# Count products placed between a tile's filter products and its edge sums on TensorE

## The diff under test

The count products of a tile, with their wait, move ahead of the tile's sums and the sums' wait. The increment of summed moves from the last count product to the last of the sums, which now ends the tile.

```diff
                 def high(n, left, right):
-                    add(psA[SW:P, C * n:C * (n + 1)], left, right)
+                    return add(psA[SW:P, C * n:C * (n + 1)], left, right)
 
                 low(0, prod[:, r, 0, :])
                 high(0, hot[:, p, j, :], prod[:, r, 2, :])
                 for i in range(3):
                     low(1 + i, prod[:, r, 3 + i, :])
-                    high(1 + i, shot[:, p, j, 1 + i, :], prod[:, r, 1, :])
+                    last = high(1 + i, shot[:, p, j, 1 + i, :], prod[:, r, 1, :])
+                last.then_inc(summed, 1)
 
             def counts(p, q, j):
                 dhot = node[:, q, j, D:ROW].bitcast(BF16)
                 add(psN[:, 0, :], khot[:, p, j, :], dhot[:, 0:D])
-                add(psN[:, 1, 0:HALF - D], khot[:, p, j, :], dhot[:, D:HALF]).then_inc(summed, 1)
+                add(psN[:, 1, 0:HALF - D], khot[:, p, j, :], dhot[:, D:HALF])
...
                     pe.wait_ge(prod_done, t + 2)
 
+                    pe.wait_ge(counts_flushed[u % 2], UN // 2 * i + u // 2 + 1)
+                    counts(p, q, j)
                     pe.wait_ge(flushed[u % 2], UN // 2 * i + u // 2 + 1)
                     sums(p, j, u % 2)
-                    pe.wait_ge(counts_flushed[u % 2], UN // 2 * i + u // 2 + 1)
-                    counts(p, q, j)
```

## What the kernel has to compute

```python
# layer 1, per edge: filter W from 20 attributes, times the source node's features
h = shifted_softplus(f_ij @ Wf1 + bf1)
W = (h @ Wf2 + bf2) * rcut_ij[:, None]
m_s = s2 * W[:, :2 * F]
m_v = (v2.reshape(e, 2 * F, 3) * W[:, 2 * F:4 * F, None]).reshape(e, 6 * F)
...
agg = jax.ops.segment_sum(x_ij, idx_i, num_segments=n)
# layer 2: a sum over the same edges, which the kernel does with a matrix of counts
msg = h[s] * norm[:, None]
out = jax.ops.segment_sum(msg, d, num_segments=n)
```

## Where the time went without the edit

| what | value |
|---|---|
| time, median of 3 | 834.11 us |
| profiled execution, its own time | 834.24 us |
| span of its trace | 832.5 us |
| granted TensorE clock, mean | 0.961 |
| TensorE matmul busy | 680.9 us (82%) |
| VectorE busy | 607.3 us (73%) |
| ScalarE busy | 520.4 us (63%) |
| GpSimd busy | 418.8 us (50%) |
| TensorE busy from 240 to 400 us | 153.35 of 160 us, clock 1.00 |
| VectorE busy from 240 to 400 us | 141.96 of 160 us |
| ScalarE busy from 240 to 400 us | 127.27 of 160 us |

### One profiled run, no edit

One profiled execution on the slowest core, in us unless ns is written; L12 is line 12 of the kernel. 1 busy time (PEld: TensorE's weight loads), 2 busy tenths in 40 slices (PEclk: granted clock), 3 DMA queues, 4 the chain that ended last, 5 costly groups with the idle time before them and its releaser, 6 DMA issues. The chain is left out here.

```text
span 832.5 us, 19534 instructions
## 1 busy us (share of the span) xinstructions
PE 680.9 (82%) x5495; PEld 499.3 (60%) x5572; DVE 607.3 (73%) x1698; ACT 520.4 (63%) x1457; POOL 418.8 (50%) x462
## 2 busy tenths in 40 slices
PE   0155375329999999999999999999999988999998
PEld 0045364227777677777677676777777766684433
DVE  1892386138898888989898888898888878876003
ACT  0255389247878787788777777878778756271120
POOL 1220064656777767776677776776777713400000
PEclk9998699559999999999999999999999999999999
DMA  7524100055454546454545545454645946400003
GB/s 173 170 79 156 77 15 1 15 184 174 147 163 157 162 157 186 145 179 145 174 151 168 176 144 169 150 179 140 190 149 170 129 66 182 100 1 0 1 0 123
DMA packets 33293, 104.98 MB, mean 126 GB/s; under 512 B 7901, under 2 KB 14416, under 8 KB 33016
## 3 DMA queue, kind: packets, MB, share of 16 engines
q0 software_dynamic: 21024, 82.40, 34.0%
q1 hardware_dynamic: 10560, 19.86, 7.9%
q10 hardware_dynamic: 1682, 2.39, 1.1%
HBM read 91.81 MB, written 9.54 MB: 122 GB/s over the span
## 5 line engine op out<-in xcount | busy, mean ns | idle before, releaser
L728 POOL DMA_INDIRECT loop_rec<-rec_dram,loop_stage x192 | 188.5, 982 | 110.9 <-DVE loop_stage L861 57.4
L999 PE MATMUL loop_psA<-loop_prod,loop_shot 128*64 128x128 f32 x2604 | 204.4, 277 | 25.6 <-DVE loop_prod L905 19.4
L788 ACT ACTIVATE loop_shot<-loop_hot,loop_rec 128x64 f32<-128x64 f32 x744 | 197.1, 337 | 28.6 <-DVE loop_hot L864 27.8
L734 POOL DMA_INDIRECT loop_node<-node_dram,loop_rec x186 | 179.5, 965 | 56.7 <-issue 50.9
L999 PEld LDWEIGHTS loop_psA<-loop_prod,loop_shot 128*64 128x64 f32 x2604 | 159.7, 137 | 76.7 <-issue 60.3
L892 DVE SCALAR_TENSOR_TENSOR loop_along<-loop_node,loop_rec,loop_along 128x128 f32<-128x128 f32 x372 | 103.2, 346 | 38.1 <-ACT loop_along L795 38.1
L905 DVE TENSOR_TENSOR loop_prod<-loop_psW,loop_node 128x384 f32<-128x384 f32 x186 | 101.8, 547 | 0.0
L901 DVE TENSOR_TENSOR loop_prod<-loop_psW,loop_node 128x256 f32<-128x256 f32 x186 | 78.1, 420 | 21.3 <-PE loop_psW L989 10.2
L985 PE MATMUL loop_psW<-bias,ones 128*128 128x512 f32 x186 | 89.4, 481 | 2.3 <-DVE loop_hr L883 1.9
L999 PE MATMUL loop_psA<-loop_prod,loop_hot 128*64 128x128 f32 x372 | 80.7, 299 | 0.0
L999 PE MATMUL loop_psN<-loop_node,loop_khot 128*128 128x128 bf16 (+1 forms) x295 | 65.5, 282 | 12.5 <-issue 12.5
(11 more groups left out here) (247 smaller groups left out, 1160.7 us busy)
## 6 DMA issues: line engine op xcount, KB each, us to landing
end_swap<-AT SPq DMA_DIRECT2D x2, 1600.0 KB, 13.6
loop_rec<-rec_dram,loop_stage POOLq DMA_INDIRECT x192, 2.6
loop_node<-node_dram,loop_rec POOLq DMA_INDIRECT x186
rec_dram<-sort_REC SPq DMA_DIRECT2D x1, 2656.2 KB
node_dram<-AGG SPq DMA_DIRECT2D x10, 256.0 KB, 2.0
sort_X<-in_x_dram SPq DMA_DIRECT2D x1, 2304.0 KB
end_X<-in_x_dram SPq DMA_DIRECT2D x1, 2304.0 KB
out_dram<-end_YO SPq DMA_DIRECT2D x9, 256.0 KB, 2.0
```

The lines of the kernel that those rows point to most:

```text
L728: pool.indirect_dma_start(out=rec[:, q, j, :], out_offset=None, in_=rec_dram, in_offset=bass.IndirectOffsetOnAxis(ap=stage[:, q, j:j + 1], ...
L734: pool.indirect_dma_start(out=node[:, q, j, :], out_offset=None, in_=node_dram, in_offset=bass.IndirectOffsetOnAxis(ap=rec[:, q, j, DST:DS ...
L788: last = act.activation(shot[:, p, j, c, :], hot[:, p, j, :], ACT.Copy, scale=rec[:, q, j, CO + c:CO + c + 1])
L999: return pe.matmul(dst, left, right, start=False, stop=False, skip_group_check=True)
```

## Timing with the edit

Run time went up by 1.9%.

The kernel with the change takes 848.85 us, the median of 4 runs (847.17 to 851.36), against 834.05 us for the kernel before (830.52 to 835.21, 4 runs). The ratio is 1.0187, with a 95% interval of [1.0145, 1.0229]: slower, by between 1.5 and 2.3%.

A forecast was written before the change was run, and what follows sets the result against it. The prediction took TensorE to bound the edge loop (busy 153.35 of 160 us between 240 and 400 us). It added 19 x 0.63 = 12.0 us of block-end waits to 834.1 us, giving 846.1 us, range 838 to 854 us.

The forecast's parts named there:

- counts can't fill the wait for products: Ordinary tiles: counts_flushed is raised after the tile's products in VectorE's stream, so counts wait for products too; nothing is removed.
- hold up the sums until VectorE has cleared psN: Block-end tiles: ScalarE has cleared psA at 304.98 us, VectorE clears psN only at 305.61 us; TensorE waits 0.63 us longer.
- 19 block ends x 0.63 us = 12.0 us: Edge loop: VectorE clears psN 20 times, the last followed by the closing only; 0.63 us taken for all others, 12.0 us.
- little returns later: Behind block ends: little of the delay comes back, since TensorE's other waits are only 3.0 us between 240 and 650 us.
- rise at the same point: Ordinary tiles: the same matmuls run in another order, and summed rises at the same point as before.
- the 83 ns by which the bias product outlasts its like: Weight loading at the seams: bias product takes 481 ns, the like product behind it 398 ns; gap may shrink or only move.
- strongest way to a faster kernel: Seams: all 83 ns vanish, 186 x 0.083 = 15.4 us less, with the flushes' 12.0 us giving 830.7 us; chance of faster 0.09.

## Review

### Why the prediction was right in its outcome, and wrong in two of its terms

**The outcome.** 846 us was forecast, in a range of 838 to 854 us, slower with a chance of 0.86. 848.85 us was measured, against 834.05 us.

**The main cause: the wait for VectorE's clear of the counts at block ends.** A block end is where a block's additions are complete: ScalarE copies out and clears psA, which holds the sums, and VectorE does so with psN, which holds the counts. VectorE is done 0.6 us after ScalarE there, and with the counts in front TensorE waits for the later of the two before it adds anything. With what came back behind them, the block ends cost 8.1 of the 14.3 us that the edge loop lost. The prediction said that counts can't fill the wait for products, as their own semaphore is raised behind the products in VectorE's stream, and that at a block end the counts, now first, hold up the sums until VectorE has cleared psN. The second half is shown by the runs. The first is right by the code, but names only one of two reasons: the change also leaves TensorE's own wait for the tile's products (`prod_done`) ahead of the counts, so they could not have run earlier even with an earlier semaphore. No run moved them ahead of it. In the kernel with the change TensorE waits 15.0 us for VectorE's clear of psN between 240 and 650 us, in 16 places, where the kernel before waited 5.5 us in 16 places for ScalarE's clear of psA. With the wait for that clear alone moved ahead of the sums, and the matmuls left in their old order, the kernel took 841.94 us against 834.53 us, and its edge loop 502.45 us against 494.80 us: 7.65 of the change's 14.3 us. With VectorE's copy and clear of psN left out in both orders, the block-end tile got shorter by the change (2.89 to 2.53 us on average) instead of longer (2.96 to 3.58 us).

**The size of that term.** The prediction took 19 block ends x 0.63 us = 12.0 us and said that little returns later. The block-end tiles did add 11.9 us, but 3.8 us came back behind them, which leaves 8.1 us. The tile right behind a block end, which had taken 2.38 to 2.70 us, now took 2.43 to 2.46 us, 1.5 us less in all. On the tile two further on from there, the waits for late products of 0.5 us each, which stood behind every fourth block end, went: 2.3 us less. The step that failed is that a delay of TensorE is a loss nearly in full because TensorE is the busiest engine: VectorE caught up during the delay, and of the 3.0 us in which TensorE had waited for products between 240 and 650 us 0.7 us were left. That the 0.63 us came out so well is in part luck. At the block end shown, TensorE idled only 0.50 us longer (0.88 against 0.38 us), since with the sums last in a tile `summed`, the signal for both clears, comes 0.11 us earlier against the next filter products (the prediction had it rise at the same point); the new order of the matmuls behind the wait then cost 0.12 us more there.

**The seams between matmul groups.** The prediction named the 83 ns by which the bias product outlasts its like as uncertain, put zero for the seams into the sum, and had those 83 ns all vanish in its strongest way to a faster kernel (830.7 us). They grew: 125 tiles away from the block ends lost 6.2 us, 0.05 us each, of which the bias product's 481 to 504 ns is about half. This is the second step that failed. With the second, short count product put back behind the sums, those tiles lost 1.3 us and the bias product took 479 ns. So it is what stands right behind the sums that costs. That the larger weight load there is the reason was argued, not shown. The two errors, 3.8 us too much and 6.2 us too little, partly cancelled; the forecast was closer than its terms.

**The weight loads.** A load of the counts' bf16 weights, 128 columns, took 97 to 98 ns, and one for the bias product, also 128 columns, 189 ns in the kernel with the change and 192 ns in the one before, all on average. The Trainium skill, TensorE: Matmul & The Clock Gate, section LDWEIGHTS (loading the stationary operand), has a load's time as its columns over 1.2, which makes an estimate of 107 ns for 128 columns. The trace is within 10 ns of it for the counts and far off for the bias product, and there the measurement decides.

### What to carry to other kernels

Work that needs no fresh operand is a filler only if every wait that stands ahead of it ends early: follow each semaphore to where it is raised in the other engine's stream, look which waits the edit leaves in front, and ask which clear comes last where accumulators are emptied. Put first the group whose accumulator is cleared first, and let it hide the other's clear. A reordering that removes nothing still changes the seams between matmul groups; at 0.05 us on each of 125 tiles away from the block ends this was 6.2 of the 14.3 us that the edge loop lost.

### What the runs showed of the hardware that was not expected

The order of matmul groups alone, on the same operands and at a granted clock of 1.00, moved a tile's time by 0.03 to 0.05 us: away from the block ends, the tiles of a group of three went from medians of 3.05, 2.50 and 2.39 us to 3.09, 2.53 and 2.44 us. On either side of the sums (64-column weights among 128-column ones) the weight loads pause. Weight loads of an ordinary tile in the kernel with the change:

```profile
349.83 0.19 PEld L985 LDWEIGHTS loop_psW<-bias,ones 128*128 128x128 f32 x1 [0.17 <-issue]
...
350.86 0.21 PEld L999 LDWEIGHTS loop_psN<-loop_node,loop_khot 128*128 128x128 bf16 x2
351.33 0.13 PEld L999 LDWEIGHTS loop_psA<-loop_prod,loop_shot 128*64 128x64 f32 x1 [0.26 <-issue]
```

Loads pause 0.26 us ahead of the sums and 0.17 us behind them, and the bias product's load behind the second pause starts together with its own matmul (349.83 us) instead of ahead of it; in the kernel before, where the counts stand in between, it starts 0.03 us ahead of it on ordinary tiles. The Trainium skill, TensorEngine Tiling (Array Packing), section Key Properties, says that changing the tiling mode drains TensorE. Pauses at both places, on every ordinary tile and in both orders (0.17 us behind the sums, 0.12 to 0.37 us ahead of them), are in line with it. They do not prove it: on one tile of three after, a pause of 0.28 us also stands ahead of the counts, whose weights are as wide as those before them. The price of the new order may then lie in what is loaded behind the second pause, 97 ns of bf16 weights before and 189 ns of the bias product's after. That fits, in sign, the 23 ns that the bias product grew and the 0.05 us of a tile; no run here isolates it.
